# Computing and spreading the state's decay row one block later in a chunked recurrent attention

## The edit

On TensorE the transpose of the decay row moves from the end of block 3 of the step before to block 0 of the step that uses it, behind the block's reads, and the eight matmul passes that spread it move from block 0 to block 1, ahead of the cross grams. The wait for the copied row (`dd_in`) moves from block 0 to block 1; block 0 waits for the copied key rows (`krow_in`) instead. On ScalarE the copy of the decay row moves from the end of block 3 to block 0, behind the copies of the queries and of the decay slots and ahead of the work for other tiles, and its wait for the previous spread goes. The calls ahead of the first tile go too.

```diff
             def decay_rows(st):
                 n = number(st)
                 act.wait_ge(dd_ps, n + 1 + CR)
-                act.wait_ge(dbc_ps, n + CR)
                 act.copy(ddT[:, :], dd_out).then_inc(dd_in, 1)
...
@@ ScalarE, body
                         if n1:
                             expand_queries(n1)
                             slots(n1)
+                        decay_rows(st)
                     if i == 1:
...
                     if pre:
                         pre_slot(tile + 1, 1 - par, s - 1)
-                    if i == 3 and n1:
-                        decay_rows(n1)
...
@@ TensorE, body
                     if i == 0:
+                        pe.wait_ge(krow_in, n + 1 + CR)
+                    if i == 1:
                         pe.wait_ge(dd_in, n + 1 + CR)
...
                         if n1:
                             state_reads(n1)
-                            decay_rows(n1)
                     if i == 0:
+                        decay_rows(st)
+                    if i == 1:
                         decay_bc(st)
-                    if i == 1:
                         if n1:
                             cross_grams(n1)
```

More of the change, by code:

```diff
@@ L565, in _ @@
             key_rows((0, 0, 0))
-            decay_rows((0, 0, 0))
             tiles(act, body)
@@ L819, in _ @@
             key_rows((0, 0, 0))
-            pe.wait_ge(krow_in, 1 + CR)
-            decay_rows((0, 0, 0))
             state_reads((0, 0, 0))
```

## What the kernel has to compute

```python
def step(S, ins):
    q_t, k_t, v_t, a_t, b_t = ins
    read = jnp.einsum('bhk,bhkv->bhv', k_t, S)
    err = read - v_t
    S = a_t[:, :, None, :] * S - b_t[:, :, None, None] * k_t[..., None] * err[:, :, None, :]
    o_t = jnp.einsum('bhk,bhkv->bhv', q_t, S)
    return (S, o_t)
```

## Where the time went without the edit

| | before |
|---|---|
| median of 3 executions | 4657.12 us (4649.61 to 4664.38) |
| profiled execution, its own time | 4664.38 us |
| its span | 4662.6 us |
| mean granted TensorE clock | 0.909 of full speed |
| TensorE matmul busy | 4068.1 us (87%) |
| VectorE busy | 3373.9 us (72%) |
| ScalarE busy | 1883.6 us (40%) |
| GpSimd busy | 3152.3 us (68%) |

### Profiler output for the unedited kernel

How to read it: one execution, slowest core, us unless ns; L and a number is a source line. 1 busy time by engine, 2 the same in 40 slices (tenths; PEclk the granted TensorE clock), 3 DMA queues, 4 the chain that set the end, 5 groups by cost and what they waited for, 6 DMA issues and landing times. The chain is left out here.

```text
span 4662.6 us, 75350 instructions
## 1 busy us (share of the span) xinstructions
PE 4068.1 (87%) x20890; PEld 3031.3 (65%) x20890; DVE 3373.9 (72%) x8843; ACT 1883.6 (40%) x4065; POOL 3152.3 (68%) x3640
## 2 busy tenths in 40 slices
PE   4788898988888898988888898888867999999998
PEld 2566565666666566666656566666546888888887
DVE  2677787877777787877777787877745676777767
ACT  3254444535444453535444453544312233323332
POOL 1777767776767677776667677776737676777663
PEclk7689899988899899999898899989868999999999
DMA  4323222323232223232222323222223233333322
GB/s 171 94 78 96 78 96 79 96 84 90 84 96 79 89 86 93 81 99 80 92 83 78 96 78 99 84 93 85 87 77 120 91 119 110 110 120 116 121 92 84
DMA packets 187141, 441.73 MB, mean 95 GB/s; under 512 B 84072, under 2 KB 92648, under 8 KB 176368
## 3 DMA queue, kind: packets, MB, share of 16 engines
q1 hardware_dynamic: 180592, 420.40, 28.0%
q0 software_dynamic: 6144, 16.79, 1.1%
HBM read 394.15 MB, written 42.99 MB: 94 GB/s over the span
## 5 line engine op out<-in xcount | busy, mean ns | idle before, releaser
L645 PE MATMUL bank<-wo,ident 128*128 128x256 f32 x2398 | 765.0, 439 | 10.8 <-DVE XQ L853 10.7
L1448 DVE TENSOR_TENSOR e_hs<-e_g,e_hs 128x512 fp32r<-128x512 f32 x248 | 509.7, 2055 | 170.4 <-ACT e_hs L1332 170.4
L645 PEld LDWEIGHTS bank<-wo,ident 128*128 128x128 f32 x2398 | 480.8, 218 | 124.9 <-DVE XQ L853 27.0
L291 POOL TENSOR_TENSOR R<-R 128x128 f32<-128x128 f32 x128 | 83.6, 653 | 678.1 <-ACT R L426 678.1
L1209 POOL TENSOR_TENSOR e_w<-e_raw,e_one 128x2048 fp32r<-128x2048 f32 x75 | 295.5, 3940 | 255.1 <-PE dn L1289 247.6
L925 DVE SCALAR_TENSOR_TENSOR acc<-bank,taps,acc 128x256 f32<-128x256 f32 x768 | 369.7, 481 | 124.3 <-ACT acc L463 103.1
L631 PE MATMUL bank<-ident,UF 128*128 128x128 f32 x1024 | 231.8, 311 | 237.4 <-DVE UF L900 212.0
L1332 ACT CAST e_hs<-e_g 128x512 fp32r<-128x512 f32 x248 | 154.0, 621 | 625.7 <-DVE e_g L1446 623.5
L1270 PE MATMUL up<-e_xs,e_w 128*128 128x512 f32 x992 | 393.9, 397 | 14.2 <-issue 11.7
L458 ACT COPY uT<-bank 128x256 f32<-128x256 f32 x512 | 190.2, 372 | 516.6 <-PE bank L631 516.0
L631 PEld LDWEIGHTS bank<-ident,UF 128*128 128x128 f32 x1024 | 125.0, 152 | 409.2 <-DVE UF L900 317.6
(11 more groups left out here) (221 smaller groups left out, 10854.6 us busy)
## 6 DMA issues: line engine op xcount, KB each, us to landing
Gk<-gram_d SPq DMA_DIRECT2D x128, 1024.0 KB, 6.9
Gq<-gram_d SPq DMA_DIRECT2D x128, 1024.0 KB, 9.0
e_raw<-in_w SPq DMA_DIRECT2D x75, 1024.0 KB, 4.9
e_xr<-xg_d SPq DMA_DIRECT2D x23, 512.0 KB, 5.7
yg_d<-e_ys SPq DMA_DIRECT2D x23, 512.0 KB, 6.5
xg_d<-PN SPq DMA_DIRECT2D x15, 768.0 KB, 10.1
xT<-in_xT SPq DMA_DIRECT2D x17, 256.0 KB, 5.9
xt<-in_x SPq DMA_DIRECT2D x16, 256.0 KB, 5.8
```

The source lines that it names most:

```text
L645: mm(bank[1][:, 256:512], ident[:, :], wo[:, 0, :], start=True, stop=True)
L1448: tt(hs[:, f % 3, 1, :], g[:, f % 2, :], hs[:, f % 3, 0, :].bitcast(F32), ALU.subtract).then_inc(lo_in, 1)
```

## A guess before measuring

The prediction took the attention stage's serial chain as the bound: 4.5 us gained and 5.5 us lost in a tile, a loss of 16 us over 16 tiles. It predicted 4672 us, range 4625 to 4715 us.

## On the chip

New time over old: 1.0069, so slower.

The changed kernel took 4689.03 us (median of 4, 4686.55 to 4692.6) against 4656.75 us (median of 4): a ratio of 1.0069, 95% interval 1.0052 to 1.0087. It is slower by 32 us; the forecast was 4672 us, slower by 15.

The account below looks back on a forecast made before the run.

Parts of the forecast that it names:

- Step 1: Attention stage: a serial chain over VectorE, TensorE and ScalarE; other work counts only where an in-order engine reaches its link late.
- Step 2: Block 0 without the spread gains some 3 us in a tile, with the removed ddT copy wait some 4.5 us.
- Step 3: Block 1: the spread delays cross grams and ScalarE's next uT copy by up to 1.15 us, losing 5.5 us a tile.
- Step 4: Whole kernel: gains and losses sum to a loss of 1 us in a tile, 16 us over 16 tiles; sign weak.
- The way to the other side: Block 1: VectorE's backlog absorbs more late ScalarE copies, block 0's gains stand, time falls to 4635 us; faster had 0.32.

Follow-up runs that it names:

- the fast order: The changed kernel with the spread of block 1 put behind the cross grams instead of ahead of them; 4535.04 us, ratio 0.9769 to the kernel before.

## Looking back

### Why the forecast had the right sign, and both its terms were too small

The measured outcome, 32 us slower, is a gain of 108 us (2.3%, 122 us by the medians) and a loss of 140 us (3.0%, 154 us by the medians).

**The main cause.** The change put the eight passes that spread the decay row (1.15 us) into block 1, ahead of the cross grams. Their place ahead of the cross grams costs the time, much more than their being in block 1: with the spread put behind the cross grams, and all else as in the changed kernel, the time was 4535.04 us instead of 4689.03 us (ratios to the kernel before 0.9769 and 1.0069). Nearly all of that loss falls behind the solve of block 2, 7.7 of 10.0 us in a tile, and it has two parts. ScalarE, which works in order, waits for the cross grams, and has other work behind them before the next copy of the serial chain (the uT copy); its wait grew from 1.39 to 2.59 us a step. And TensorE itself comes late to the transposes of block 2: 1.44 us behind the solve, against 0.79 us with the spread behind the grams and 0.35 us before the change.

How the two share it shows in the fast order with ScalarE's copy of the cross grams alone made to wait for the spread. Behind the solve of block 2 that costs 2.9 us in a tile, in the first two steps nearly all of it (2.3 us, where the changed kernel lost 2.5 us); in the other six steps it costs 0.6 us, and the changed kernel lost 5.2 us. So ScalarE's lateness accounts for 2.9 of the 7.7 us there, and the rest is TensorE's own. (Each of these figures is a mean over 14 tiles of one execution of each kernel.) The whole time of that kernel was 4697.34 us (1.009), as long as that of the changed kernel, but half of its loss lies behind the solve of block 3 (5.2 us, against 1.7 us in the changed kernel): that the two times agree is no proof of one path.

**Step 1, a serial chain in which an in-order engine comes late: right.** The Trainium skill, "Perfetto Trace Analysis", Per-engine timelines, calls ScalarE's queue a strict FIFO; the trace agrees, since nothing that stood behind the copy of the cross grams ran in those 2.59 us. No engine's busy time changed by more than 0.6%.

**Step 2, the gain, put at 4.5 us in a tile of eight steps: right in kind, too small.** The stretches from one solve to the next show 0.9 us behind block 0, 6.4 us behind block 1 and 1.7 us behind block 3, 9.0 us in all, or 144 us in 16 tiles; the kernel that keeps the gain without most of the loss was 108 to 122 us faster than the kernel before. The term that was mis-sized is block 0 without the spread, put at 3 us. I took it as a few late steps; it was seen in seven of the eight, by 0.2 to 1.7 us, since TensorE was late for the transposes of block 1 by a little in most of them. I also counted 0.9 us less TensorE work in a block 0, 7.0 us in a tile; TensorE was busy there for 36.2 us in a tile instead of 48.0, 11.8 us less, with the granted clock at 0.95 instead of 0.85. The other part, the first transposes of a step that waited for the copy of the decay row, was put at 23 us. Moving the transpose and the copy along with the spread was worth 31 us with the spread ahead of the cross grams (4719.7 against 4689.03 us) and 34 us with it behind them (4569.44 against 4535.04 us); by the ratios 44 and 14 us. That term was about right.

**Step 3, the loss, put at 5.5 us in a tile by ScalarE's late copy: right in place, half its size, and the larger part of the mechanism is missing.** (4.5 us and four times 0.3 us are 5.7 us; the sum was off by 0.2.) The stretch behind the solve of block 2 grew by 10.8 us, 5.3 us in the first four steps of a tile and 5.5 us in the last four. ScalarE's delay alone, in the kernel with its copy held back, cost 2.3 us in the first four, where the forecast had 4.5 us, and 0.6 us in the last four, where it had 1.2 us: VectorE's convolution did absorb it there, as forecast. What failed is that TensorE's own lateness was put at nothing. Its transposes of block 2 started 8.7 us later in a tile than before (1.44 us instead of 0.35 us behind the solve, eight times), and the uT copies only 2.3 us later behind them. Three things stand in that 8.7 us. One is the load: with the spread behind the cross grams the transposes are at 0.79 us, and the stretch is still 3.2 us longer than before; eight passes added to block 1 behind the cross grams, with block 0 left as it was, made it 1.6 us longer and cost about 20 us (ratio 1.0042). The second is the order: behind the cross grams the spread overlaps a neighbouring row spread (0.53 us in one block), ahead of them it does not. The third is the clock. How large each is was not measured alone.

**Step 4, the sum, 1 us in a tile: a small difference of two terms, and 1.9 us in fact.** Both terms were about half of what they are, so their difference kept its sign. That the sign held, and the time came within 17 us, is luck: two errors of 4.5 and 5.3 us in a tile nearly cancelled. The way to the other side that the forecast named, an absorbed ScalarE delay with the gains standing, is close to what the kernel with the spread behind the cross grams does: there the delay is not absorbed but absent, and the time is 2.3% below that of the kernel before.

**What the clock did.** Over the attention stage the granted clock was 0.91 both before and after the change, and this mean hides a shift. From the transposes of block 0 to those of block 1 it rose from 0.85 to 0.95; from those of block 1 to those of block 2 it fell from 0.96 to 0.85. In the last four steps of a tile this is where TensorE comes late: in one of these blocks four passes took 2.10 us instead of 1.15 us right ahead of the transposes. With the spread behind the cross grams the clock is 0.95 there and 0.96 over the stage; with that order and ScalarE's copy held back it is 0.92 there and 0.91 over the stage. No run holds the clock and the order apart, so whether the lower clock is a cause of the late transposes or comes with the same waits stays open.

### What to carry to other kernels

When work is moved inside an in-order program, ask what now stands behind it: the same eight passes, two lines apart, made this kernel 0.7% slower or 2.3% faster. Put what another engine waits for first, and what is needed a block later behind it. In a serial chain look in each round at which engine comes last: here a copy held back by 1.2 us cost the next solve 1.2 us in the first two steps of a tile and 0.1 us on average in the six others, while the loaded engine itself was late in most of them. Ask of the engine that takes the added work, too, whether it still reaches its own link in time. And read the clock by the stretch: a mean over the stage that stays the same can hide a fall in one block and a rise in another. When one held-back wait gives back the whole time, compare where it is lost before calling it the same path.

### What the runs showed of the hardware

- Two groups of short matmuls on different partitions (8 rows at 32, 8 rows at 0), issued one right behind the other, overlapped: the first pass of the later group started (1180.15 us) before the last passes of the earlier one (1180.25 us). With the cross grams they took 1.77 us instead of the 2.30 us of an order in which the cross grams stood between them.
- Where the spread was put at the end of block 0, an idle time of 0.88 us on TensorE was followed by the lower clock level in one block: four passes took 1.99 us instead of 1.15 us, and eight short ones 2.07 us instead of 1.15 us. It does not always go so: in the kernel before, 1.13 us of idle time ahead of 1565.60 us was followed by a granted clock of 1.00 over the next 2.6 us.
- When the eight passes moved by one block, ahead of the cross grams, the granted clock went from 0.85 to 0.95 in the block that they left and from 0.96 to 0.85 in the block that they entered, at a mean of 0.91 before and after. Behind the cross grams the same passes left it at 0.95 in that block.
